# Other places in the plan for broadcasts, loads, zero fills and rounding, and a last attention block normalised by 128 columns

## What was changed

The matmul of RB comes one V fill later in a chunk, behind Q 0 and V 1 2; DG keeps its place ahead of Q 0. At the start, the column means (CM) of the first weight half come behind the first chunk's DG and RB, and those of the second half behind the first K fills. The first own-token load moves into chunk 3, and the norms of tiles 0 to 11 one chunk later (chunks 5, 6, 9, 10, 13, 14 for 4, 5, 8, 9, 12, 13). The 24 zero fills, 3 per chunk in chunks 4 to 11, become 2, 2, 5, 5, 5, 5 in chunks 6 to 11. The 120 rounding pieces, 12 per chunk in chunks 5 to 14, become 6, 12, 12, 22, 22, 22, 24 in chunks 9 to 15. The last gathers and sums of expert outputs (GY, BL, FD) join the fills of stage 3, which are spread over 97% of the stage's weight instead of all of it. The last attention block multiplies by its reciprocals in four pieces of 128 columns, and the output product (WO) of each of the last four tiles waits for its own piece.

```diff
--- before.py
+++ after.py
@@ -72,6 +72,8 @@
     return WEIGHT.get(s[0], 0)
 
 
+ZF_N = [0, 0, 0, 0, 0, 0, 2, 2, 5, 5, 5, 5, 0, 0, 0, 0]
+PR_N = [0, 0, 0, 0, 0, 0, 0, 0, 0, 6, 12, 12, 22, 22, 22, 24]
 N_RQ = 24
 N_RO = 54
 
@@ -83,7 +85,7 @@
         L += [("XL", "own", c + 1)]
     L += [("K", c, 0), ("K", c, 1), ("KS", c, 0)]
     if c == 0:
-        L += [("XL", "own", 1)]
+        L += [("CM", 1), ("XL", "own", 1)]
     if o >= 0:
         L += [("XS", "oth", o, 0), ("XS", "oth", o, 1)]
     L += [("K", c, 2)]
@@ -116,10 +118,12 @@
     L += [("V", c, 1, 1)]
     if c == 0:
         L += [("CM", 5)]
-    L += [("Q", c, 0)]
     if c < 15:
-        L += [("DG", c + 1), ("RB", c + 1)]
-    L += [("V", c, 1, 2), ("Q", c, 1), ("V", c, 1, 3), ("VS", c, 1)]
+        L += [("DG", c + 1)]
+    L += [("Q", c, 0), ("V", c, 1, 2)]
+    if c < 15:
+        L += [("RB", c + 1)]
+    L += [("Q", c, 1), ("V", c, 1, 3), ("VS", c, 1)]
     return L
 
 
@@ -134,7 +138,7 @@
 
 
 def ln_steps(ts):
-    L = [("OX", 0)] if ts[0] == 0 else []
+    L = []
     for t in ts:
         L += [("LN", t), ("NS", t)] + ([("OX", t + 1)] if t < 15 else [])
     return L
@@ -147,13 +151,15 @@
 
 def chunk_extra(c):
     L = []
-    Z = [("ZF", 3 * (c - 4) + n) for n in range(3)] if 4 <= c < 12 else []
+    Z = [("ZF", n) for n in range(sum(ZF_N[:c]), sum(ZF_N[:c + 1]))]
     if c >= 3 and c % 4 == 3:
         L += [("LO", c // 4)]
-    if c >= 4 and c % 4 in (0, 1):
+    if c == 3:
+        L += [("OX", 0)]
+    if c >= 4 and c % 4 in (1, 2):
         b = c // 4 - 1
-        L += ln_steps(range(4 * b + 2 * (c % 4), 4 * b + 2 * (c % 4) + 2))
-    R = [("PR", 12 * (c - 5) + n) for n in range(12)] if 5 <= c < 15 else []
+        L += ln_steps(range(4 * b + 2 * (c % 4) - 2, 4 * b + 2 * (c % 4)))
+    R = [("PR", n) for n in range(sum(PR_N[:c]), sum(PR_N[:c + 1]))]
     if c == 8:
         L += [("RQ", 0, n) for n in range(N_RQ)]
     if c == 10:
@@ -237,17 +243,17 @@
         L += [("WO", t, 1), ("YS", t)]
         if t + 3 < 16:
             L += [("GY", t + 3), ("BL", t + 3)]
-    return L
+    return L + [("GY", 15), ("BL", 15), ("FD", 13), ("FD", 14), ("FD", 15)]
 
 
 def build_plan():
     P = [("XL", "own", 0), ("WL", 0), ("WL", 1), ("WL", 2), ("WL", 3)]
     P += [("CMG",)] + [("XS", "own", 0, j) for j in range(4)]
-    P += [("ST", "own", 0), ("CM", 0), ("SL", "own", 0), ("VR", "own", 0), ("CM", 1), ("DG", 0), ("RB", 0)]
+    P += [("ST", "own", 0), ("SL", "own", 0), ("VR", "own", 0), ("DG", 0), ("RB", 0), ("CM", 0)]
     P += stage_fills(0)
     fills = [stage_fills(4), stage_fills(8), stage_fills(12) + after_fills(),
              ffn_fills() + out_fills(list(range(12)))]
-    frac = [1.0, 1.0, 0.88, 1.0]
+    frac = [1.0, 1.0, 0.88, 0.97]
     nkl = 0
     stored = 4
     u = 0
@@ -323,7 +329,8 @@
     nu = len(UNITS)
     P += [("M", nu - 2), ("M", nu - 1), ("P", nu // 2 - 2), ("P", nu // 2 - 1), ("C", 31), ("BC", 31)]
     P += [("N", 31, m) for m in range(5)]
-    P += out_fills(list(range(12, 16)))
+    for t in range(12, 16):
+        P += [("WO", t, 0), ("WO", t, 1), ("YS", t)]
     return P
 
 
@@ -700,7 +707,9 @@
                 i, tq = tt // 4, tt % 4
                 if tt == 0 and n2 == 0:
                     t.wait_ge(M["wo_in"], 32)
-                if tq == 0 and n2 == 0:
+                if i == 3:
+                    t.wait_ge(M["cx_v"], 32 + tq)
+                elif tq == 0 and n2 == 0:
                     t.wait_ge(M["cx_v"], 8 * i + 8)
                 for hp in range(8):
                     t.matmul(bank[:, :], qc[i][:, hp, tq * 128:tq * 128 + 128],
@@ -856,7 +865,11 @@
                 if k < 4:
                     released(v, ("BC", bl))
                     v.reciprocal(rs[:, 128 * k:128 * k + 128], rs[:, 128 * k:128 * k + 128]).then_inc(M["nb_v"], 1)
-                else:
+                    if bl == 31:
+                        v.wait_ge(M["nb_v"], 4 * bl + k + 1)
+                        v.tensor_tensor(qc[i][:, hp, 128 * k:128 * k + 128], cu[:, 128 * k:128 * k + 128],
+                                        rs[:, 128 * k:128 * k + 128], ALU.mult).then_inc(M["cx_v"], 1)
+                elif bl < 31:
                     v.wait_ge(M["nb_v"], 4 * (bl + 1))
                     v.wait_ge(M["ce_v"], 3 * bl + 3)
                     v.tensor_tensor(qc[i][:, hp, :], cu[:, :], rs[:, :], ALU.mult).then_inc(M["cx_v"], 1)
```

## The program it belongs to

```python
xn = _layernorm(x)                        # x: 2 sequences x 8192 tokens x 1024, no gain, no bias
# attention, 16 heads of 64, causal over the 8192 tokens of a sequence
q, k, v = heads(xn @ Wq), heads(xn @ Wk), heads(xn @ Wv)
ctx  = softmax(mask_causal(q @ k.T / 8)) @ v
attn = ctx @ Wo + bo
# feed-forward: 8 experts (inner 512), top 2 of sigmoid scores, and a shared one (inner 1024)
s = sigmoid(xn @ gate_w.T + lb_bias); topw, topi = top_k(s, 2); topw = topw / (sum(topw) + 1e-8)
for e in range(8):
    wmean = (topw * (topi == e)).sum() / max((topi == e).sum(), 1)    # over all tokens of both sequences
    out += where(any(topi == e), (silu(xn @ gw[e].T) * (xn @ uw[e].T)) @ dw[e].T * wmean, 0)
out += (silu(xn @ sgw.T) * (xn @ suw.T)) @ sdw.T
return x + attn + out
```

## The kernel as it stood

| what | value |
|---|---|
| time, median of 3 runs | 2300.36 us (2291.36 to 2440.74) |
| the profiled execution's own time | 2289.36 us |
| its span on the slowest core | 2287.6 us |
| TensorE matmul busy | 2018.7 us (88%) |
| VectorE busy | 964.6 us (42%) |
| ScalarE busy | 1267.1 us (55%) |
| GpSimd busy | 394.9 us (17%) |
| spans of the eight cores | 2246.8 to 2287.6 us |

### One profiled run, no edit

How to read it: one execution, slowest core, us unless ns; L and a number is a source line. 1 busy time by engine, 2 the same in 40 slices (tenths; PEclk the granted TensorE clock), 3 DMA queues, 4 the chain that set the end, 5 groups by cost and what they waited for, 6 DMA issues and landing times.

```text
span 2287.6 us, 36598 instructions; the slowest of 8 cores (2246.8 to 2287.6 us)
## 1 busy us (share of the span) xinstructions
PE 2018.7 (88%) x14652; PEld 814.5 (36%) x14652; DVE 964.6 (42%) x2095; ACT 1267.1 (55%) x1484; POOL 394.9 (17%) x572
## 2 busy tenths in 40 slices
PE   4788569696999999999999889999999999999895
PEld 1344224232333333333333223333344544444332
DVE  3443336463555554434334452323243434343554
ACT  0111125343666667776777676656666666666451
POOL 1000011111111111010100012331022222222341
PEclk9899789897999999999999999999999999999897
DMA  7543679887798797784753484574367565745784
GB/s 122 118 107 76 191 131 163 151 155 175 125 195 167 139 183 139 146 168 95 141 102 93 120 263 133 162 230 129 79 221 175 169 182 153 202 129 159 220 295 160
DMA packets 194761, 358.30 MB, mean 157 GB/s; under 512 B 87712, under 2 KB 120864, under 8 KB 185376
## 3 DMA queue, kind: packets, MB, share of 16 engines
q0 software_dynamic: 63616, 208.80, 39.3%
q1 hardware_dynamic: 130976, 147.16, 26.3%
HBM read 359.02 MB, written 132.12 MB: 215 GB/s over the span
## 4 chain that ended last, share of the span: by engine, by line
PE 66%; DMA 12%; issue 9%; DVE 6%; ACT 4%; POOL 3%; SPq 1%; POOLq 0%; ACTq 0%; DVEq 0%
PE psS L606 11%; PE psF L580 10%; PE psC L627 9%; PE psF L572 8%; PE psF L684 8%; PE psR L636 5%; DMA xo<-x_own 4%; PE psF L695 4%; PE psF L663 4%; ACT pt L1211 3%; DMA k_sp<-kst 3%; PE psF L590 3%; PE psF L672 2%; DMA xs_d<-xnb,sl_i 1%; POOL yb L1391 1%
## 5 line engine op out<-in xcount | busy, mean ns | idle before, releaser
L1211 ACT ACTIVATE pt<-psS,nsh 128x1024 bf16<-128x1024 f32 (+13 forms) x1280 | 1169.2, 955 | 602.8 <-PE psS L608 591.9
L606 PE MATMUL psS<-qc,ring 64*128 64x512 bf16 (+13 forms) x1280 | 409.5, 349 | 39.7 <-ACT pt L1211 33.4
L608 PE MATMUL psS<-qc,ring 64*128 64x512 bf16 (+13 forms) x1280 | 410.0, 349 | 0.0
L627 PE MATMUL psC<-pt,ring 128*64 128x512 bf16 (+13 forms) x2560 | 352.0, 355 | 18.1 <-DVE pt L839 15.7
L572 PE MATMUL psF<-xr,wqkv 128*128 128x512 bf16 x1024 | 247.8, 390 | 34.6 <-DVE kst L812 34.6
L580 PE MATMUL psF<-wqkv,xr 128*128 128x512 bf16 x1024 | 256.3, 398 | 21.4 <-DVE kst L812 19.0
L636 PE MATMUL psR<-pt,ones_bf 128*32 128x512 bf16 (+13 forms) x2560 | 232.7, 354 | 0.0
L606 PEld LDWEIGHTS psS<-qc,ring 64*128 64x128 bf16 x1280 | 103.6, 93 | 291.4 <-issue 172.0
L812 DVE TENSOR_TENSOR kst<-psF,rb 128x512 bf16<-128x512 f32 x128 | 87.6, 685 | 219.0 <-PE psF L572 173.8
L1200 ACT ACTIVATE vst<-psF,l_all 128x512 bf16<-128x512 f32 x64 | 44.0, 688 | 235.6 <-PE psF L580 235.6
L627 PEld LDWEIGHTS psC<-pt,ring 128*64 128x64 bf16 x2560 | 92.1, 108 | 205.3 <-issue 158.9
(11 more groups left out here) (187 smaller groups left out, 1950.3 us busy)
## 6 DMA issues: line engine op xcount, KB each, us to landing
ring<-k_sp SPq DMA_DIRECT2D x80, 512.0 KB, 6.8
ring<-v_sp SPq DMA_DIRECT2D x80, 512.0 KB, 9.3
xr<-x_ch POOLq DMA_DIRECT2D x32, 1024.0 KB, 12.5
yr_d<-st POOLq DMA_DIRECT2D x96, 256.0 KB, 2.9
k_sp<-kst SPq DMA_DIRECT2D x64, 256.0 KB, 11.3
v_sp<-vst SPq DMA_DIRECT2D x32, 512.0 KB, 8.0
xs_d<-qc POOLq DMA_DIRECT2D x24, 512.0 KB, 8.4
xo<-x_own SPq DMA_DIRECT2D x16, 512.0 KB, 11.8
```

What stands on the lines that cost most here:

```text
L606: t.matmul(psS[u % 2][:, n0:512], ring[pc % 4][0:64, 0, kc:kc + 128], qc[i][0:64, hp, n0:512], start=True, stop=True, tile_position=(0, 0))
L608: t.matmul(psS[u % 2][:, 512 + n0:1024], ring[pc % 4][64:128, 0, kc:kc + 128], qc[i][64:128, hp, n0:512], start=True, stop=True, tile_posi ...
L627: t.matmul(psC[64 * h:64 * h + 64, n0:512], ring[pc % 4][:, 1, vc + 64 * h:vc + 64 * h + 64], pt[u % NPT][:, h, n0:512], start=(kt == 0), ...
L1211: s.activation(pt[u % NPT][:, :, n0:512], psS[u % 2][:, :].rearrange("p (h n) -> p h n", h=2)[:, :, n0:512], AF.Exp, scale=0.125, bias=nsh ...
```

## Expected

The prediction took TensorE to bound the kernel, with early holes mostly from VectorE standing on transfers. Its terms, -60 - 20 - 25 - 6 - 5 + 45 = -71 us, led from 2300 to 2229 us, range 2175 to 2280 us.

## Timing with the edit

The kernel now needs 3.1% less time.

The changed kernel took 2225.05 us (median of 4 runs, 2224.05 to 2227.81) against 2296.77 us before (4 runs); the ratio is 0.9689, with a 95% interval from 0.9655 to 0.9723. Some runs on the chip were disturbed, and the ratios leave those out.

A forecast was written before the change was run, and what follows sets the result against it.

The forecast's parts named there:

- the broadcast: RB matmul over 16 chunks: behind another fill it hides most of its 35.0 us wait, 25 us less.
- the emptier early chunks: Chunks 4 to 8, freed of most zero fills and rounding: own-token loads 60 us less, K stores 20 us less.
- the second term: Emptier early chunks: loads 60 us and K stores 20 us less, 45 us coming back in later chunks.
- the end: Kernel's end: early gathers and normalising by pieces save about 10 us, 5 lost where fills run out before attention.
- The loads: Own-token loads for norms in the early chunks: about 60 us less, three waits gone or short.
- The K stores: Early chunks, where VectorE waits on K stores and banks are not emptied: 20 us less.
- What came back: Crowded rounding in chunks 12 to 15: norms of chunks 13 and 14 wait, +25 us; stores and loads +20 us.
- The start: Kernel's start: the earlier first K fill gives 6 us, less than its advance, because weight transfers bind there.
- The forecast's way to a slower kernel: Doubled rounding saturates DMA, shared weights late, five or six 23.5 us waits return: about 2350 us; slower by over 2%: 0.05.

## Afterwards

### Why the prediction was right

The forecast was 2229 us (range 2175 to 2280) and 71 us of gain; 2225.05 us and a ratio of 0.9689 (-71.4 us) were measured. The two large terms, the broadcast and the emptier early chunks, held within the noise. That the total came out within 4 us is luck: each of the large parts is known to no better than 12 us, inside the second term errors cancelled, and the end gave no gain.

**The main cause is the later broadcast of the deviations, with the emptied early chunks worth about as much.** This short matmul, put behind one more V fill and nothing else changed, made the kernel 32.4 us faster (ratio 0.9859, 0.9806 to 0.9912); put back to its old place in the whole change, it cost some 46 us. The moved zero fills, rounding, norms and their loads together gave 33.5 us. TensorE had waited 35.0 us in 16 chunks for VectorE to build the broadcast's operand; with the broadcast later, 4.9 us are left of it. The forecast gave this step 25 us, a part of the wait alone, and that is inside the interval of 20 to 45 us. The trace shows why it can be more: on the slowest core, 8 of the 15 broadcasts that moved had been followed by 6 us at a mean granted clock of 0.50 to 0.77; after the move alone it is 1.00 behind all of them. In chunk 2 a wait of 2.66 us was followed by matmuls at a granted clock of 0.72, eight of them in 3.00 us instead of 1.89, so that the chunk lost 4.0 us (40.23 against 36.26 us from K fill to K fill).

**The emptier early chunks came out at the forecast's net, by other terms.** The forecast: norm tiles' loads cost 60 us less, K stores 20 us less, and 45 us come back where the rounding is crowded, -35 us in all. The two moves together, of zero fills and rounding and of norms and loads, measured -33.5 us (0.9801 to 0.9907). The mechanism was right: TensorE's waits for K outputs that VectorE had not yet taken out of a bank fell from 90.9 to 47.3 us with these two moves alone, and to 52.6 us in the whole change. The terms, by VectorE's waits in the whole change:
- The loads, too large by a third: three long waits for norm tiles, 23.6, 17.6 and 24.5 us, were to be gone or short, and VectorE's waits for norm tiles fell from 77.4 to 37.9 us over the span. Only the second of the three is gone. In place of the first, the K store next in VectorE's order took 17.4 us, behind the same V stores and first K and V loads in SyncE's queue. The third only moved with the norms, from chunk 8 to chunk 10, and is still 18.0 us; why that tile waits is not shown.
- The K stores: the forecast of 20 us less was wrong. VectorE's waits for them rose from 45.1 to 65.2 us. One of 18.9 us has gone; two that came new are the one just named and one of 21.4 us beside the crowded rounding.
- What came back was less than 45 us: from 800 to 1130 us VectorE waited 10.1 us for norm tiles and those 21.4 us for a K store, against 3.8 us for both from 860 to 1200 us before.

VectorE's waits on these two transfers over the span, in the kernel before:

```profile
DVE xnb L869 <- DMA xo<-x_own: 77.4, 8, 24.5
...
DVE kst L812 <- DMA k_sp<-kst: 45.1, 6, 18.9
```

and in the changed kernel (us in total, times, longest):

```profile
DVE kst L821 <- DMA k_sp<-kst: 65.2, 6, 21.4
...
DVE xnb L882 <- DMA xo<-x_own: 37.9, 9, 18.0
```

Of the two it is the moved zero fills and rounding that are shown to gain (ratio 0.9932 alone, up to 0.9990). The moved norms alone lost 21.6 us. Whether they gain beside the moved traffic stays open: putting them back into the whole change gave 0.9734 against 0.9689, with overlapping intervals. No run took the moved traffic out of the whole change, so its worth beside the later broadcast is not measured.

**The start was forecast at 6 us, and neither that nor nothing is excluded.** With the column means alone moved, the K fills of chunk 1 began 11.9 us earlier and the ratio was 0.9991 (0.9968 to 1.0015, up to 7 us faster). In the traces 5.5 us of the lead are left at the end; which wait took the rest is not shown.

**The end was forecast at 5 us and gave none.** The early gathers and sums of expert outputs with the last block in four pieces, alone, measured 1.0030 (0.9988 to 1.0073). The forecast's gain of 10 us was there, 44.5 to 33.8 us after the attention's last product. Its price was mis-sized: 5 us were set for the fills running out early, and the stretch from the first output product to that last product grew from 100.9 to 133.8 us, some of it taken off the stretch before, since the fills are spread over less. The masks of the last block wait behind sums that stand on transfers: TensorE waits 26.8 us for masks there, and 0.6 us before. In the whole change it waits 55.2 us for masks instead of 15.7, 28.9 us of them from 2040 to 2200 us.

**The forecast's way to a slower kernel did not come.** It had the doubled rounding fill the DMA engines until the shared weights arrive late and five or six waits of 23.5 us come back. They are filled, 0.94 to 0.96 from 900 to 1200 us, and TensorE works 92 to 94 of 100 us in it, as it did before at a share of 0.59 to 0.78 (92.4, 92.2 and 91.0 us). No wait of TensorE names a load of the shared weights. Long waits of VectorE for norm tiles or K stores stand in two places behind chunk 9, the 18.0 and 21.4 us above, and around these TensorE works 81.9 and 84.4 of 100 us.

The four parts measured apart (broadcast -32.4, the two moves -33.5, start -2.1, end +6.9) add to -61.1 us; the whole is at -71.4 us, and the difference lies inside their intervals.

### What to carry to other kernels

When a short matmul waits for an operand that another engine is building, put one more independent matmul group between them, and look in the trace for slower matmuls behind the hole, to count them with it. Before moving a step that waits on a transfer, look at what else waits for the same burst next in that engine's order: the wait may only change its name. Moving the traffic beside it away ended such a wait here (17.6 us in chunk 5), but not the one behind other stores and loads (23.6 us in chunk 4). Steps that wait on a late transfer do not belong ahead of small steps of the same engine that the critical engine needs.

### What was not expected of the hardware

A hole of a few microseconds can cost TensorE's clock, and need not. Busy time around two broadcasts of the kernel before, in chunks 1 and 2 (PE, PEld, DVE, ACT, POOL, granted clock, DMA share, GB/s):

```profile
131.00:134.00 3.00, 0.40 (x2) 0.22 (x3) 2.39 (x4) 0.00 (x0) 0.00 (x0) 1.00 0.00 0
134.00:139.00 5.00, 5.00 (x48) 3.25 (x47) 1.38 (x2) 0.69 (x1) 0.00 (x0) 1.00 0.00 0
```

```profile
169.00:172.00 3.00, 0.50 (x9) 0.32 (x6) 2.40 (x4) 0.00 (x0) 0.00 (x0) 1.00 0.00 0
172.00:178.00 6.00, 5.84 (x44) 3.78 (x45) 0.74 (x3) 0.69 (x1) 0.00 (x0) 0.72 0.00 0
```

Both holes leave TensorE 0.4 to 0.5 us of work in 3 us. After the first the clock stays at its upper level of 2.4 GHz; after the second the stretch's mean is 0.72, between the two levels. What decides between them is not shown.

A transfer that one engine starts can be slow beside those of another. With the norms alone moved, the load of the second norm tile (SyncE's queue, 512 KB) stands on the chain with 31.79 us, beside the first nine rounding pieces and two zero fills (GpSimd's queue):

```profile
306.57 31.79 DMA xo<-x_own
```

In the whole change, where neither is started at that place, the norm load on the chain took 12.75 us. The Trainium skill, "DMA: Bandwidth & Descriptors", section "Issuing engines are not separate DMA queues", says that transfers run on the same 16 DMA engines and interleave, whichever engine started them; these two durations agree with it.
